# The last attention of a hybrid network: row maxima of two heads in one VectorE instruction

## The chip, the cores and the metric

The kernel runs on the eight cores of one Trainium2 chip as one program. Four cores take one image of two; up to the last stage each of the four does the same work on its image, and in the last stage each makes a quarter of the outputs. The metric is the device time in microseconds of the slowest core. The median of three runs is compared; all eight cores take part in every run.

## What is computed

The program is a chain of four layers (neighbourhood attention, a state-space scan, causal attention with a mixture of experts, causal attention with a spectral filter). Only the attention of the last layer is touched. Per image there are 4096 tokens of 128 channels and 8 heads of 16 channels:

```python
qkv = x @ w_attn
q, k, v = jnp.split(qkv, 3, axis=-1)          # 8 heads of 16 channels
att = jnp.einsum('bqhd,bkhd->bhqk', q, k) * scale
att = jnp.where(causal[None, None, :, :], att, -jnp.inf)
att = jax.nn.softmax(att, axis=-1)
out = jnp.einsum('bhqk,bkhd->bqhd', att, v).reshape(Bt, Tt, Ct)
return out @ w_proj
```

## The kernel before

`attention_pairs` (from L537) works on pairs of heads, `u` = 0 and 1, four pairs in all. The scores are made twice. A first time with queries on the partitions, 128 queries (tile `t`) against 512 keys (chunk `ck`), only to find each query's maximum: this is a **top**, made by `maximum(n)` on TensorE, one matmul (L724) for each head of the pair. A second time with keys on the partitions, with the maximum already folded into the query rows, for exp and for the product with the values.

A top puts its two score tiles into two banks of `max_ps`, a ring of three PSUM banks (`M_RING` = 3) of 512 floats. `slot(n, u)` numbers the tiles, two for each top, and one more for every block of 512 queries, where the block's maxima are transposed through the same ring (`turn`, L737, read out at L845). Tile g lies in bank g % 3. Before TensorE writes tile g it waits until tile g − 3 has been reduced (the semaphore `reduced`, L723); VectorE waits for `max_ready`, reduces a tile to one column of `part_max` (L830) and counts `reduced` up by one. On the diagonal (`ck == s`) a tile is 128, 256, 384 or 512 wide, and a second pair of matmuls (L730) adds the mask.

TensorE's order is written out at the end of its program as 288 **batches**. A batch has some tops, then the second scores of two key tiles (`score`, L696, with masks at L702 and L704 on the diagonal), then the other tops, then the product with the values for the two key tiles of the batch before (`weigh`, L747). `maxima_before` sets how many tops a batch gets. Worked out from it: 22 tops go ahead of the first batch, 230 batches have two tops (one ahead of the scores, one behind them), 31 batches have three (two ahead, one behind), one has one and 26 have none. ScalarE takes exp of the second scores (L814).

Of the kernel before, what the change touches and what calls it, by code (L numbers as in the profile page):

```python
# [21 lines left out]
ALU = mybir.AluOpType  # L22
ACT = mybir.ActivationFunctionType
AX = mybir.AxisListType.X
# [392 lines left out]
E_RING, M_RING, PW_RING, O_RING = 2, 3, 6, 4  # L417
# [121 lines left out]
def attention_pairs(nc, k, tag, scale, v_all, q0_buf, k0_buf, qk_parts, qk_dram, ctx_dram, c_heads, X, w_out):  # L539

    with ExitStack() as c:
        m = Memory(nc, c)
        exp_ps, max_ps = m.ps(f"{tag}_exp_ps", [P, E_RING, 2, CH]), m.ps(f"{tag}_max_ps", [P, M_RING, CH])
# [6 lines left out]
        part_max = m.sb(f"{tag}_part_max", [P, 2, SB, NSB])  # L550
# [20 lines left out]
        hidden_made, parts_stored, cleared, max_ready, reduced, step, split, scored, weighted, used, emitted = (  # L571
            m.sem(f"{tag}_{n}") for n in ("hidden_made", "parts_stored", "cleared", "max_ready", "reduced", "step", "split", "scored", "weighted", "used", "emitted"))
# [8 lines left out]
        def slot(n, u):  # L581
            return 2 * n + u + sum(after < n for after in turn_after)

        def turn_slot(B):
            after = next(n for n, block in turn_after.items() if block == B)
            return slot(after, 1) + 1

        @block.gpsimd
        def _(pool):
            pool.memset(hidden[:, :], NEG).then_inc(hidden_made, 1)  # L590

            for n in range(4):
                if n < 2:
                    pool.wait_ge(loaded[0][n], 192)
                pool.dma_start(qk_dram.ap()[0, n // 2, n % 2], qk_parts[n // 2][n % 2][:, :].bitcast(F32)).then_inc(parts_stored, 16)
            pool.wait_ge(parts_stored, 64)
            clear_feed(pool, q[1], kk[1], cleared)

            for _, s in BLOCKS[-NSB:]:
                pool.wait_ge(ctx_loaded[s], 32)  # L600
                cols = slice(s * CH, (s + 1) * CH)
                pool.tensor_tensor(values[:, cols], even[:, cols], odd[:, cols], ALU.add).then_inc(summed, 1)  # L602
# [81 lines left out]
        def _(pe):  # L684
# [94 lines left out]
            for n, (_, i) in enumerate(ENDS):  # L779
                after = max(after + 1, BLOCK_END[LAST[i]] // 2 + HEADS_LAG)  # L780
                ends.setdefault(min(after, BATCHES), []).append(n)
# [36 lines left out]
        @block.vector  # L818
        def _(dve):
            def small(ins, n):  # L820
                ins.then_inc(step, 1)
                dve.wait_ge(step, n)

            for n in range(TOTAL3):
                B, p, s, t, ck = tops[n]
                width = (t + 1) * P if ck == s else CH
                for u in range(2):
                    g = slot(n, u)
                    dve.wait_ge(max_ready, g + 1)
                    dve.tensor_reduce(part_max[:, u, t, ck:ck + 1], max_ps[:, g % M_RING, 0:width], AX, ALU.max).then_inc(reduced, 1)  # L830
                if t == SB - 1 and ck == s:
                    dve.wait_ge(reduced, slot(n, 1) + 1)
                    small(dve.tensor_reduce(minus[:, :, :], part_max[:, :, :, 0:s + 1], AX, ALU.max, negate=True), 2 * B + 1)
                    if B >= 2:
                        dve.wait_ge(max_ready, turn_slot(B - 2) + 1)
                    small(dve.tensor_copy(parts[:, B % 2, 0, :, :], minus[:, :, :]), 2 * B + 2)
                    dve.tensor_tensor(parts[:, B % 2, 1, :, :], minus[:, :, :], parts[:, B % 2, 0, :, :].bitcast(F32), ALU.subtract)\
                       .then_inc(split, 1)
                if n in turn_after:
                    B = turn_after[n]  # L840
                    g = turn_slot(B)
                    dve.wait_ge(max_ready, g + 1)
                    if B >= 2:
                        dve.wait_ge(placed[B % 2], 64 * (B // 2))
                    dve.tensor_copy(rows[:, B % 2, :], max_ps[0:4 * SB, g % M_RING, 0:P]).then_inc(reduced, 1)  # L845
            def spread_inverses(i):

                s = BLOCKS[LAST[i]][1]
                cols = slice(s * DEN, (s + 1) * DEN)
                dve.wait_ge(den_loaded[s], 32)  # L850
                dve.tensor_tensor(den[:, 0, cols], den[:, 0, cols], den[:, 1, cols], ALU.add).then_inc(den_summed, 1)
                dve.wait_ge(den_summed, i + 1)
                dve.reciprocal(den[:, 0, cols], den[:, 0, cols]).then_inc(inverted, 1)
                dve.wait_ge(inverted, i + 1)
                dve.tensor_tensor(spread[:, i % SPREAD_RING, :, :], heads[:, P:].unsqueeze(2).to_broadcast([P, D3, DEN]),
                                  den[:, 0, cols].unsqueeze(1).to_broadcast([P, D3, DEN]), ALU.mult).then_inc(spread_made, 1)

            dve.wait_ge(heads_loaded, 16)
            for i in range(SPREAD_RING):
                spread_inverses(i)  # L860
            for n, (kind, i) in enumerate(ENDS):
                at = slice(BLOCKS[LAST[i]][1] * CH, (BLOCKS[LAST[i]][1] + 1) * CH)
                product = max_ps[:, n % M_RING, :]
                if kind == "spread":

                    dve.wait_ge(summed, i + 1)
                    dve.wait_ge(heads_ready, n + 1)
                    dve.tensor_tensor(values[:, at], values[:, at], product, ALU.mult).then_inc(heads_read, 1)
                    if i + SPREAD_RING < NSB:
                        spread_inverses(i + SPREAD_RING)  # L870
                else:

                    dve.wait_ge(heads_ready, n + 1)
                    dve.tensor_tensor(X[:, at], X[:, at], product, ALU.add).then_inc(heads_read, 1)
# [1903 lines left out]
```

## Time and profile before

| | |
|---|---|
| median of three runs | 2724.88 us (2722.69 to 2730.05) |
| the profiled execution, its own time | 2705.98 us |
| its span, slowest core (core 5) | 2704.2 us |
| spans of the other cores | 2681.7 to 2700.7 us |
| mean granted TensorE clock of core 5 | 0.933 |
| TensorE busy | 2330.2 us, 86% |
| VectorE busy | 1985.0 us, 73% |
| ScalarE busy | 1499.2 us, 55% |

The span runs from the first to the last instruction of a core; 1.8 us of the profiled execution lie outside it. Busy shares are means over all stages. The touched stage runs from 1498.8 us (first L724) to 2374.2 us (last L845), roughly a third of the span.

### The profile page before, as it was taken

The numbers are of one execution on the slowest core, as the hardware profiler recorded it, in microseconds if no ns is written. First come the engines' busy times: TensorE is split into PE (matmuls) and PEld (weight loads), VectorE is DVE, ScalarE is ACT, GpSimd is POOL, SyncE is SP. The second block draws the span as 40 slices with busy tenths as digits, with TensorE's granted clock in tenths as the row PEclk, the third lists the DMA queues.
The fourth block names the chain that finished last, engine by engine and source line by source line (L and its number), as shares of the span: only waits on it lengthen the run. The fifth ranks groups of instructions, "written<-read, shape, count | busy, mean of one in ns | idle before, by whom it ended". The sixth has DMA issues, their size and how long they took to land. (4 is left out here: it accounts for less than half of the span.)

```text
span 2704.2 us, 38942 instructions; the slowest of 8 cores (2681.7 to 2704.2 us)
## 1 busy us (share of the span) xinstructions
PE 2330.2 (86%) x13169; PEld 1248.6 (46%) x13169; DVE 1985.0 (73%) x3774; ACT 1499.2 (55%) x2763; POOL 824.5 (30%) x610
## 2 busy tenths in 40 slices
PE   4989966778877779999889699999999999976898
PEld 3766742233333226777565333333333333323665
DVE  6767765899999977777567578788888877645443
ACT  4877853555555535667503045556666676633664
POOL 2223231988888860000346110000000000021542
PEclk9999986999999999999889579999999999987999
DMA  3000001222222200000000610000000000125551
GB/s 111 2 2 2 2 16 42 79 79 79 81 93 86 79 23 1 1 1 1 9 1 1 172 38 21 6 26 34 8 25 35 5 3 5 33 94 158 165 160 57
DMA packets 60312, 124.06 MB, mean 46 GB/s; under 512 B 10876, under 2 KB 38884, under 8 KB 54436
## 3 DMA queue, kind: packets, MB, share of 16 engines
q1 hardware_dynamic: 59396, 110.89, 13.7%
q0 software_dynamic: 720, 10.68, 1.0%
q8 instruction: 107, 1.75, 0.3%
q14 instruction: 89, 0.73, 0.1%
HBM read 94.87 MB, written 23.27 MB: 44 GB/s over the span
## 5 line engine op out<-in xcount | busy, mean ns | idle before, releaser
L830 DVE TENSOR_REDUCE l3s_part_max<-l3s_max_ps 128x1 f32<-128x512 f32 (+3 forms) x1152 | 674.4, 640 | 186.2 <-PE l3s_max_ps L724 123.3
L814 ACT ACTIVATE l3s_weights<-l3s_exp_ps 128x1024 f32<-128x1024 f32 (+1 forms) x576 | 517.8, 952 | 373.7 <-PE l3s_exp_ps L696 231.4
L2472 PE MATMUL ss_y_ps<-ss_hc,ident 128*128 128x512 f32 x512 | 264.8, 644 | 76.9 <-POOL ss_hc L2589 33.0
L2606 POOL TENSOR_TENSOR ss_drive<-ss_dx,ss_b_row 128x1024 f32<-128x1024 f32 x128 | 313.4, 2467 | 47.3 <-DVE ss_h L2651 45.6
L2651 DVE TENSOR_TENSOR_SCAN ss_h<-ss_decay,ss_state,ss_drive 128x512 f32<-128x512 f32 x256 | 312.6, 1266 | 0.0
L747 PE MATMUL l3s_out_ps<-l3s_weights,l_v_all 128*32 128x512 f32 (+3 forms) x2304 | 302.7, 588 | 0.0
L2538 ACT ACTIVATE ss_decay<-ss_delta,mb_a 128x512 f32<-128x512 f32 x256 | 174.9, 689 | 204.9 <-DVE ss_h L2651 204.8
L602 POOL TENSOR_TENSOR l_part<-l_q,l_k 128x512 f32<-128x512 f32 x8 | 10.2, 1271 | 838.5 <-DMA l_k<-l_ctx 838.5
L724 PE MATMUL l3s_max_ps<-l_k,l_q 48*128 48x512 f32 (+3 forms) x576 | 199.9, 503 | 42.6 <-DMA l_k<-l_part 21.5
L724 PE MATMUL l3s_max_ps<-l_part 48*128 48x512 f32 (+3 forms) x576 | 182.8, 461 | 16.4 <-DVE l3s_part_max L830 11.2
L2472 PEld LDWEIGHTS ss_y_ps<-ss_hc,ident 128*128 128x128 f32 x512 | 98.4, 201 | 193.7 <-issue 76.1
L724 PEld LDWEIGHTS l3s_max_ps<-l_k,l_q 48*128 48x128 f32 x576 | 88.5, 201 | 204.6 <-DVE l3s_part_max L830 158.9
L2096 ACT ACTIVATE na_prob<-na_neg,na_low 128x330 f32<-128x330 f32 x256 | 143.7, 562 | 62.7 <-DVE na_low L2152 62.7
L2152 DVE CUSTOM_DVE_ANT_0 na_neg<-na_s_ps,na_table 128x330 f32<-128x330 f32 x256 | 113.0, 499 | 68.0 <-PE na_s_ps L2024 67.8
L724 PEld LDWEIGHTS l3s_max_ps<-l_part 48*128 48x128 f32 x576 | 78.4, 185 | 181.6 <-DVE l3s_part_max L830 156.8
L1834 DVE TENSOR_TENSOR lf_w_low<-lf_w_ps,lf_w_high 128x512 bf16<-128x512 f32 x128 | 86.3, 690 | 96.1 <-ACT lf_w_high L1822 96.1
L1751 PE MATMUL lf_w_ps<-lf_toep,lf_u 128*128 128x512 f32 x384 | 130.7, 455 | 13.5 <-DMA lf_u<-stu_u_freq 10.4
L1072 DVE CUSTOM_DVE_ANT_0 l2s_prob<-l2s_score_ps,l2s_zero 128x512 f32<-128x512 f32 (+2 forms) x144 | 92.7, 647 | 55.7 <-PE l2s_score_ps L974 39.4
L1037 ACT ACTIVATE l2s_high<-l2s_turned_ps 128x512 fp32r<-128x512 f32 (+2 forms) x144 | 80.7, 560 | 89.5 <-PE l2s_out_ps L1001 84.2
L1736 POOL TENSOR_TENSOR lf_toep<-stu_toep_raw,lf_toep 128x544 fp32r<-128x544 f32 x64 | 86.8, 1358 | 136.3 <-ACT lf_toep L1807 136.0
L974 PE MATMUL l2s_score_ps<-l_k,l_q 128*128 128x512 f32 (+3 forms) x432 | 120.5, 406 | 3.3 <-POOL l2s_ones L1058 2.8
L2661 DVE TENSOR_TENSOR ss_hc<-ss_h,ss_c_ps 128x1024 f32<-128x1024 f32 x96 | 115.4, 1202 | 3.8 <-issue 1.7
(371 smaller groups left out, 4525.4 us busy)
## 6 DMA issues: line engine op xcount, KB each, us to landing
ss_b_row<-ss_rows_dram SPq DMA_DIRECT2D x32, 1024.0 KB, 4.8
stu_toep_raw<-stu_spectra SPq DMA_DIRECT2D x128, 136.0 KB, 3.2
ss_c_row<-ss_rows_dram SPq DMA_DIRECT2D x32, 256.0 KB, 4.9
l_qk<-l_part POOLq DMA_DIRECT2D x4, 2048.0 KB
stu_u_freq<-ot_u_hat SPq DMA_DIRECT2D x32, 256.0 KB, 4.2
lf_u<-stu_u_freq SPq DMA_DIRECT2D x32, 256.0 KB, 3.5
l_ctx<-l3s_out SPq DMA_DIRECT2D x128, 34.0 KB
l_part<-l_qk SPq DMA_DIRECT2D x32, 128.0 KB
```

The lines of the kernel that those rows point to most:

```text
L724: mm = pe.matmul(max_ps[:, g % M_RING, 0:width], q[p % 2][r:r + QROWS, (SB * s + t) * P:(SB * s + t + 1) * P], kk[p % 2][u][r:r + QROWS, c ...
L747: mm = pe.matmul(out_ps[r:r + 32, q0:CH], v_all[:, at:at + 32], weights[:, e % PW_RING, u, q0:CH], start=(j < 2), stop=(j >= SB * s + SB - ...
L814: act.activation(weights[:, e % PW_RING, :, q0:CH], exp_ps[:, e % E_RING, :, q0:CH], ACT.Exp, scale=scale)\
L830: dve.tensor_reduce(part_max[:, u, t, ck:ck + 1], max_ps[:, g % M_RING, 0:width], AX, ALU.max).then_inc(reduced, 1)
L974: mm = pe.matmul(out, q[a][:, rows], kk[b][:, cols], start=(i == 0), stop=(i == 2), skip_group_check=True)
L1751: mm = pe.matmul(w_ps[:, g % W_BANKS, :], u[:, un, f, par, :], toep[tn][:, s % T_RING, :, late:late + OWN_R * NK], start=(un + tn == 0), s ...
L2096: act.activation(prob[:, g % PROB_RING, :], neg[:, h, :], ACT.Exp, scale=-1.0, bias=low[:, h:h + 1], accum_out=total[:, t % RING, h:h + 1] ...
L2472: mm = pe.matmul(y_ps[:, half, :], k["ident"][:, :], hc[:, g % HC_RING, half, :], start=(n == 0), stop=(n == NST - 1), skip_group_check=True)
L2538: act.activation(decay[:, s % A_RING, :], delta[:, g // NST % 2, half, :], ACT.Exp, scale=a[:, half, g % NST:g % NST + 1])\
L2606: pool.tensor_tensor(drive[:, g % U_RING, :, :], dx[:, c % 2, :, :], row, ALU.mult).then_inc(S["driven"], 1)
L2651: dve.tensor_tensor_scan(h[:, g % H_RING, half, :], decay[:, s % A_RING, :], drive[:, g % U_RING, half, :], state[:, g % NST, half:half + ...
L2661: dve.tensor_tensor(hc[:, g % HC_RING, :, :], h[:, g % H_RING, :, :], row, ALU.mult).then_inc(S["weighed"], 1)
```

## The change

Where the first tile of a top lies in bank 0 or 1 of the ring, its second tile lies in the next bank, and one VectorE instruction now reduces both: it waits for the second tile, reads two banks, writes the two columns of `part_max` and counts `reduced` up by two. Where the first tile lies in bank 2, the second lies in bank 0, and the two tiles are reduced one by one as before. TensorE's, ScalarE's and the queues' programs are the same.

```diff
-                for u in range(2):
-                    g = slot(n, u)
-                    dve.wait_ge(max_ready, g + 1)
-                    dve.tensor_reduce(part_max[:, u, t, ck:ck + 1], max_ps[:, g % M_RING, 0:width], AX, ALU.max).then_inc(reduced, 1)
+                first = slot(n, 0) % M_RING
+                if first + 1 < M_RING:
+                    dve.wait_ge(max_ready, slot(n, 1) + 1)
+                    dve.tensor_reduce(part_max[:, :, t, ck:ck + 1], max_ps[:, first:first + 2, 0:width], AX, ALU.max).then_inc(reduced, 2)
+                else:
+                    for u in range(2):
+                        g = slot(n, u)
+                        dve.wait_ge(max_ready, g + 1)
+                        dve.tensor_reduce(part_max[:, u, t, ck:ck + 1], max_ps[:, g % M_RING, 0:width], AX, ALU.max).then_inc(reduced, 1)
```

Worked out for all 576 tops from `slot`, the first tile lies in bank 0 for 195 tops, in bank 1 for 191 and in bank 2 for 190: 386 tops are reduced by one instruction and 190 by two.

The first place is VectorE's program between two transposes of block maxima (L833 makes a block's maxima, L836 and L837 split them, L845 copies a transposed block out). Before:

```order
L830 TENSOR_REDUCE l3s_part_max<-l3s_max_ps 128x1 x4
L845 CAST l3s_rows<-l3s_max_ps 16x128
L830 TENSOR_REDUCE l3s_part_max<-l3s_max_ps 128x1 x60
L833 TENSOR_REDUCE l3s_minus<-l3s_part_max 128x8
L836 CAST l3s_parts<-l3s_minus 128x8
```

With the change, the start of the same place (L835 is the single reduction of before, L850 the copy at L845 of before):

```order
L835 TENSOR_REDUCE l3s_part_max<-l3s_max_ps 128x1 x2
L830 TENSOR_REDUCE l3s_part_max<-l3s_max_ps 128x2
L850 CAST l3s_rows<-l3s_max_ps 16x128
L830 TENSOR_REDUCE l3s_part_max<-l3s_max_ps 128x2 x2
L835 TENSOR_REDUCE l3s_part_max<-l3s_max_ps 128x1 x2
L830 TENSOR_REDUCE l3s_part_max<-l3s_max_ps 128x2 x2
```

What were sixty single reductions in a row is now a repeating group of three tops: two tops in one instruction each (128x2), then one top in two instructions (128x1 x2). A row that is shown as x2 stands for two instructions.

The second place is TensorE's program in the middle of the stage, where a batch has two tops; it reads the same before and with the change:

```order
L724 MATMUL l3s_max_ps<-l_part 128x512 x2
L696 MATMUL l3s_exp_ps<-l_part 128x512 x4
L724 MATMUL l3s_max_ps<-l_part 128x512 x2
L747 MATMUL l3s_out_ps<-l3s_weights,l_v_all 32x512 x4
L724 MATMUL l3s_max_ps<-l_part 128x512 x2
```

Each L724 row is one top: a batch has a top, four matmuls of second scores, a top, four matmuls with the values. Nothing moved on this engine.

## Rows read from the trace of the kernel before

**Rows 1.** The page: busy time by engine, and two engines in 40 slices.
```profile
PE 2330.2 (86%) x13169; PEld 1248.6 (46%) x13169; DVE 1985.0 (73%) x3774; ACT 1499.2 (55%) x2763; POOL 824.5 (30%) x610
...
PE   4989966778877779999889699999999999976898
...
DVE  6767765899999977777567578788888877645443
```

**Rows 2.** Busy time of each engine in five stretches of the span, granted clock.
```profile
core 5: us, PE busy (x) PEld busy (x) DVE busy (x) ACT busy (x) POOL busy (x), PEclk, DMA share, GB/s
500.00:1000.00 500.00, 388.23 (x815) 153.58 (x815) 463.65 (x389) 266.84 (x491) 426.37 (x175) 0.93 0.23 78
...
1498.80:1545.00 46.20, 33.56 (x88) 16.37 (x88) 28.71 (x62) 2.05 (x2) 3.26 (x5) 0.50 0.87 231
...
1545.00:1600.00 55.00, 52.84 (x251) 21.65 (x254) 36.85 (x68) 22.40 (x28) 16.58 (x5) 0.62 0.12 35
...
1600.00:2135.00 535.00, 506.49 (x3248) 204.67 (x3248) 453.22 (x827) 335.11 (x382) 0.00 (x0) 0.99 0.06 21
2135.00:2300.00 165.00, 156.77 (x1016) 60.90 (x1016) 131.75 (x236) 114.47 (x127) 0.00 (x0) 1.00 0.02 5
```

**Rows 3.** The chain of waits that ended last: its longest early piece.
```profile
2501.85 3.58 DMA lf_u<-stu_u_freq
```

**Rows 4.** Timeline at the end of the attention: last addition, next stage's first matmul.
```profile
2412.39 0.69 DVE L874 TENSOR_TENSOR X<-X,l3s_max_ps 128x512 f32<-128x512 f32 x1 [0.68 <-PE l3s_max_ps L774]
...
2416.90 5.46 PE L299 MATMUL stu_ln_mean<-X,mean_w 128*128 128x512 f32 x6 [4.55 <-PEq L118]
```

**Rows 5.** Waits from 1500 to 2370 us: total, times, longest.
```profile
PEld l3s_max_ps L724 <- DVE l3s_part_max L830: 315.6, 481, 1.7
ACT l3s_weights L814 <- PE l3s_exp_ps L696: 229.8, 196, 4.9
...
DVE l3s_part_max L830 <- PE l3s_max_ps L724: 123.3, 206, 9.0
```

**Rows 6.** Timeline of one batch: start, length, engine, line, count, wait ahead.
```profile
1901.03 0.50 PE L724 MATMUL l3s_max_ps<-l_part 48*128 48x512 f32 x2
...
1901.56 2.48 DVE L830 TENSOR_REDUCE l3s_part_max<-l3s_max_ps 128x1 f32<-128x512 f32 x4 [0.99 <-PE l3s_max_ps L724]
...
1901.84 0.96 PE L724 MATMUL l3s_max_ps<-l_part 48*128 48x512 f32 x2
...
1902.31 0.18 PEld L724 LDWEIGHTS l3s_max_ps<-l_part 48*128 48x128 f32 x1 [0.51 <-DVE l3s_part_max L830]
1902.73 0.16 PEld L747 LDWEIGHTS l3s_out_ps<-l3s_weights,l_v_all 128*32 128x32 f32 x8 [0.24 <-issue]
...
1903.72 0.19 PEld L724 LDWEIGHTS l3s_max_ps<-l_part 48*128 48x128 f32 x2 [0.84 <-DVE l3s_part_max L830]
1903.73 0.50 PE L724 MATMUL l3s_max_ps<-l_part 48*128 48x512 f32 x2
...
1904.26 1.29 DVE L830 TENSOR_REDUCE l3s_part_max<-l3s_max_ps 128x1 f32<-128x512 f32 x2 [0.21 <-PE l3s_max_ps L724]
```

**Rows 7.** The reductions of L830 by width: count, busy us, mean ns, idle ahead.
```profile
L830 DVE TENSOR_REDUCE l3s_part_max<-l3s_max_ps 128x1 f32<-128x512 f32 x960 | 603.4, 684 | 134.3 <-PE l3s_max_ps L724 123.3 <-PE l3s_max_ps L730 7.1
L830 DVE TENSOR_REDUCE l3s_part_max<-l3s_max_ps 128x1 f32<-128x384 f32 x64 | 32.7, 553 | 24.9 <-PE l3s_max_ps L730 23.3
L830 DVE TENSOR_REDUCE l3s_part_max<-l3s_max_ps 128x1 f32<-128x256 f32 x64 | 24.2, 420 | 6.1 <-PE l3s_max_ps L730 5.4
L830 DVE TENSOR_REDUCE l3s_part_max<-l3s_max_ps 128x1 f32<-128x128 f32 x64 | 15.6, 286 | 20.9 <-PE l3s_max_ps L730 20.7
```

**Rows 8.** Instructions of 1024 elements that read two banks: VectorE's and ScalarE's.
```profile
L2661 DVE TENSOR_TENSOR ss_hc<-ss_h,ss_c_ps 128x1024 f32<-128x1024 f32 x96 | 115.4, 1202 | 3.8 <-issue 1.7 <-DVE ss_h L2651 1.4
...
L814 ACT ACTIVATE l3s_weights<-l3s_exp_ps 128x1024 f32<-128x1024 f32 x482 | 468.1, 1022 | 334.7 <-PE l3s_exp_ps L696 231.4 <-PE l3s_exp_ps L704 102.9
```

**Rows 9.** Timeline: second top of the next batch, whose scores lie on the diagonal.
```profile
1905.20 0.49 PE L724 MATMUL l3s_max_ps<-l_part 48*128 48x512 f32 x2
```

## The prediction, on record before the result

> **What bounds the kernel now.** I read the page first: TensorE is busy 86% of the span and VectorE 73% [rows 1], but these are means over many stages. The table of stretches narrows it to the touched one: from 1600 to 2300 us, where most of the stage lies, TensorE shows about 95% busy, VectorE 453 of 535 and then 132 of 165 us, and the clock is granted almost fully, 0.99 and 1.00, the level of 2.4 GHz [rows 2]. So neither engine is plainly free. The chain of waits shows as its longest early piece one at 2501.85 us [rows 3], behind this stage, so it says nothing here; but the next stage's first matmul starts 4.5 us after the attention's last addition [rows 4], so the stages follow each other and every microsecond of this one counts in the end.
>
> The list of waits names both directions: TensorE's weight loads of L724 sit idle 315.6 us until VectorE's reduction, and VectorE idles 123.3 us until L724 [rows 5]. When each of two engines waits for the other, the time is set by a loop that runs through both, and the busy shares don't show its length. The timeline of one batch does [rows 6]. Counting from the batch's first pair of score matmuls (1901.03):
>
> - both matmuls of the first top start at 0, side by side; the first reduction starts at 0.53
> - a reduction takes 0.684 [rows 7], so the first ends at 0.53 + 0.69 = 1.22; four take 2.48, so they start every (2.48 − 0.68) / 3 = 0.60
> - the second top's second tile lies in the bank of the first top's first tile (three banks); its load starts at 1902.31, that is 1.28, 0.06 behind that reduction's end
> - the value matmuls start at 1902.73 = 1.70, and the next batch at 1903.73 = 2.70.
>
> The loop is 0.53 + 0.69 + 0.06 + 0.42 + 1.00 = 2.70 us: one matmul, **one** reduction, one refill, the value matmuls. VectorE's four reductions end at 1.56 + 2.48 = 1904.04 and the next starts at 1904.26: it has 0.21 us to spare in each batch. The wait of 0.84 us in front of the next batch, put down to VectorE [rows 6], is not one: the reduction that frees that bank is the third, which starts at 0.53 + 2 × 0.60 = 1.73 and ends at 2.42, 0.28 before the start. There the loads wait for the value matmuls ahead of them. Part of the 315.6 us is of this kind.
>
> **What the change costs.** It removes 386 of 1152 reductions and adds nothing elsewhere. What it alters is when a bank comes free: with a merged reduction the first bank is released with the second.
>
> The trace of before has no reduction of 1024 elements. By width, reductions take 286, 420, 553 and 684 ns [rows 7], 133 for each 128 elements, so 684 + 4 × 133 = 1216 ns, and a VectorE instruction that reads 1024 elements of PSUM takes 1202 [rows 8]. I take 1.22. The bounds: 1.02, ScalarE's mean for 1024 elements over two banks [rows 8], since no row of VectorE shows 1024 elements in less; and 2 × 0.684 = 1.37, if nothing is saved. On VectorE itself a pair costs 2 × 0.60 = 1.20 of its time, a merged one about 1.22 − 0.08 = 1.14 (0.08 is how far one reduction's record overlaps the next, 0.68 − 0.60). So the gain is 0.06 us a pair and the loss for whoever waits for the first bank 1.22 − 0.69 = 0.53.
>
> The Trainium skill, "Perfetto Trace Analysis", section "Optimizing Scalar/DVE Operations", says that larger grouped operations help throughput if the engine is saturated, and that where VectorE is not saturated but causes bubbles on others, breaking instructions up may let work finish sooner. By the first half the sum would be a gain, by the second a loss; this trace, with 0.21 us of slack a batch, is the second case.
>
> Tops repeat as merged (M), merged, single (S), so batches of two tops come as MS, MM, SM: from `slot` I count 76, 79 and 75.
>
> - **MM, MS**: the loop holds 1.22 instead of 0.69: 2.70 + 0.53 = 3.23.
> - **SM**: the loop itself stays 2.70. But its second top's tiles are complete at 1.28 + 0.53 = 1.81, the merged reduction runs to 3.03, and the next batch's second tile needs the first of those banks: 3.09 instead of 2.70. The next batch is an MS, whose merged reduction waits for that tile: +0.39 there. Behind MM the same delay falls on a batch that starts with a single one, whose chain takes the first tile, which is on time; I cost it at nothing, hidden by the 1.28 that its own refill takes anyway.
>
> Sum: 79 × 0.53 = 41.9; 76 × (0.53 + 0.39) = 69.9; 75 × 0. The 31 batches of three tops refill twice in a row, each refill behind a reduction of which two in three are merged: between 0.53 and 1.06, I take 0.8: 24.8. The 22 tops ahead, about 7 times merged behind merged, where a refill of 0.5 is laid open, partly in the stretch that waits for data: 3. Together 140.
>
> Off this come three covers. In 64 batches the scores lie on the diagonal and TensorE comes to the second top late by itself, at 1905.20 − 1903.73 = 1.47 instead of 1.28 [rows 9]: 64 × 2/3 × 0.19 = 8. Of the tops 128 in 576 are diagonal, 320 wide on average, so that a merged one adds 0.33 and not 0.53: 0.22 × 155 × 0.2 = 7. In the stage's first 100 us the granted clock is 0.50 and then 0.62 [rows 2], so much of it at the level of 1.2 GHz; TensorE's own steps are longer there and cover some: 5. That leaves **+120 us**. ScalarE doesn't come into it: it waits for scores 229.8 us already [rows 5].
>
> The profiled execution would go from 2705.98 to 2826. The median of the runs shown is 18.9 us above it; on that scale I predict 2724.9 + 120 = **2845 us**, 4.4% slower.
>
> **The rivals.**
>
> *VectorE is the bound after all.* For it: 123 us of VectorE's idle time are small against its busy time, and its four reductions fill 2.48 of 2.70 us. Then each merged pair gains 0.06: 386 × 0.06 = 23, 2702 us. Against: the 0.21 us of slack. It decides if the refill were not in the loop. Chance 0.05. The skill's section named above gives about 125 ns of access overhead for a VectorE instruction on PSUM; by that page the gain would be 386 × 0.125 = 48 us, an estimate, and 2677 us; the 0.60 us from start to start in this trace, against 0.53 for 512 elements at its own slope, bears out 0.07 at most. Of the 0.05, 0.01 is for this larger gain.
>
> *The later release is hidden anyway.* For it: a second tile is refilled while TensorE could still have other work, and a diagonal batch shows such cover. Then the 0.06 and the delays about cancel, 2725 us. Against: in TensorE's order nothing stands between the refill and the value matmuls, and the row at 1902.31 waits 0.51 us for VectorE [rows 6]. Chance 0.04.
>
> *The clock falls.* With longer waits TensorE's busy share in the loop falls from 95% to some 2.65/3.2, 82%; in the scan stage a share of 388 in 500 goes with a clock of 0.93 [rows 2]. At 0.93 an eighth of the batches would run at half clock, where the 0.53 + 0.42 + 1.00 = 1.95 us of the loop that are TensorE's double: 261 / 8 × 1.95 = 64 more, 2909 us. Against: most of the stage's waits are short and evenly spread. Chance 0.06.
>
> *The change reaches less than it says.* The listing of the order shows it at two tops in three throughout; nothing is left of this one.
>
> **How the numbers follow.** The forecast has 0.85. Its own range comes from the unknown reduction: at 1.37 the 155 batches that start merged lose 0.15 more, the delay behind SM and the three-top batches too, about (155 + 75 + 31) × 0.15 = 39, so 2884; at 1.02 they lose 0.20 less, −52, so 2793. Values near 1.2 are far likelier than either end, but the covers and the three-top batches are estimates of some 15 us each. The range **2795 to 2890** leaves out the faster and the equal case and most of the clock's: about 2 in 10 with the forecast's own tails. A change within 0.3%, 8 us, is about what a measurement of this kernel can't tell from none. Chances: faster 0.05, same 0.04, slower 0.91.
>
> **What would show it.** Right: 386 reductions of 1024 elements (and narrower) at about 1.2 us; the middle of the stage with batches of about 2.7, 3.2 and 3.6 us in turn; VectorE's busy time in the stage lower by some 386 × (1.37 − 1.22) = 58 us and yet its idle time for L724 up from 123 us by over 100; the stage's end, last L845, near 2494 us instead of 2374; all other stages of equal length. Wrong: a merged reduction that takes far from 1.2 us, a granted clock under 0.97 between 1600 us and the stage's end, or refills that no longer stand ahead of the value matmuls because TensorE is late for another reason.

## The result, and the profile after

| | before | after |
|---|---|---|
| median of four runs each | 2727.47 us (2722.69 to 2739.59) | 2944.20 us (2939.44 to 2964.83) |
| ratio, with its 95% interval | | 1.0782 (1.0733 to 1.0830) |
| the profiled execution, its own time | 2705.98 us | 2941.6 us |
| its span, slowest core | 2704.2 us (core 5) | 2939.8 us (core 4) |
| mean granted TensorE clock, core 5 | 0.933 | 0.890 |

Some executions of any of these kernels run longer, at a lower clock on the cores of one die or of both; they are in the medians and their ranges, but not in the ratios, and the profiles are of others.

The kernel became 7.8% slower, some 217 us. I had predicted 120, with 2890 us as the upper end: the direction was right, the size was not.

The page answers to [rows 1]: busy time by engine, then two engines and TensorE's granted clock in 40 slices of 73.5 us each.

```profile
PE 2477.4 (84%) x13155; PEld 1295.6 (44%) x13169; DVE 1979.3 (67%) x3388; ACT 1502.1 (51%) x2763; POOL 825.4 (28%) x610
...
PE   5989957877877799998868888888888888877898
...
DVE  6767765999999677756655555576667666646443
PEclk9999977999989999998965666798989899988889
```

VectorE has 386 instructions fewer and its busy time is hardly lower, while TensorE, whose program did not change, is busy 147 us longer (each on its slowest core). The same matmuls taking longer points to a lower clock, and the last row shows where: six slices from the start of the stage on, the 21st to the 26th, stand at 0.5 to 0.7.

To see how much each part of the stage lost, it is cut at the same instructions in both kernels, tops 0, 22 and 186 and the last one, so that every stretch holds the same work. The first stretch is what goes ahead of the first batch; the second, the **early part**, holds all batches of three tops; the third, the **late part**, has batches of two. These are the stretches of core 5, before the change:

```profile
core 5: us, PE busy (x) PEld busy (x) DVE busy (x) ACT busy (x) POOL busy (x), PEclk, DMA share, GB/s
1498.83:1537.67 38.84, 26.59 (x68) 13.25 (x68) 23.23 (x51) 0.00 (x0) 2.37 (x4) 0.50 0.89 218
1537.67:1791.30 253.63, 236.55 (x1335) 95.36 (x1334) 199.15 (x370) 133.19 (x151) 17.48 (x5) 0.88 0.08 26
1791.30:2371.40 580.10, 553.74 (x3651) 220.89 (x3649) 471.91 (x855) 388.54 (x441) 3.83 (x3) 0.99 0.06 21
```

And the same three stretches of the changed kernel, on the same core:

```profile
1500.99:1543.54 42.55, 26.21 (x67) 11.19 (x67) 22.83 (x36) 0.00 (x0) 2.37 (x4) 0.50 0.89 224
1543.54:1890.96 347.42, 301.70 (x1335) 113.58 (x1335) 203.84 (x258) 133.80 (x151) 17.48 (x5) 0.66 0.05 16
1890.96:2590.95 699.99, 612.85 (x3651) 238.19 (x3649) 465.40 (x595) 390.24 (x442) 3.80 (x3) 0.95 0.05 17
```

The loss is 3.7 + 93.8 + 119.9 = 217.4 us. That the medians lie as far apart is partly chance: the profiled executions differ by 236 us, the spans of core 5 by 228, of which 9 us lie behind the stage and 2 ahead of it. Cut at the same instructions on all eight cores, up to the last L845 (L850 with the change), the stage loses 224 us on average, so core 5 is no exception. The early part lost 37% of its length and the late part 21%. The early part's clock fell from 0.88 to 0.66, the late part's from 0.99 to 0.95. Eight value matmuls in the early part show the lower level, 1.2 GHz, directly: 1.93 us here, 1.07 us in the late part.

```profile
1705.27 1.93 PE L747 MATMUL l3s_out_ps<-l3s_weights,l_v_all 128*32 128x512 f32 x8
```

In the late part the timeline of three batches (start, length, engine, line, count, wait ahead) answers to [rows 6]. They start at 2225.76, 2228.46 and 2232.23, and the next at 2235.68: an SM batch of 2.70 us, an MS batch of 3.77 and an MM batch of 3.45, whose second top lies on the diagonal (M stands for a merged top, S for one with single reductions). L830 is the merged reduction, L835 the single one.

```profile
2226.29 1.29 DVE L835 TENSOR_REDUCE l3s_part_max<-l3s_max_ps 128x1 f32<-128x512 f32 x2
...
2227.64 1.23 DVE L830 TENSOR_REDUCE l3s_part_max<-l3s_max_ps 128x2 f32<-128x1024 f32 x1
2228.46 0.18 PEld L724 LDWEIGHTS l3s_max_ps<-l_k,l_q 48*128 48x128 f32 x1 [0.84 <-DVE l3s_part_max L835]
...
2228.92 0.18 PEld L724 LDWEIGHTS l3s_max_ps<-l_k,l_q 48*128 48x128 f32 x1 [0.28 <-DVE l3s_part_max L830]
...
2229.53 1.23 DVE L830 TENSOR_REDUCE l3s_part_max<-l3s_max_ps 128x2 f32<-128x1024 f32 x1 [0.66 <-PE l3s_max_ps L724]
...
2230.67 1.36 DVE L835 TENSOR_REDUCE l3s_part_max<-l3s_max_ps 128x1 f32<-128x512 f32 x2
2230.81 0.18 PEld L724 LDWEIGHTS l3s_max_ps<-l_k,l_q 48*128 48x128 f32 x1 [1.35 <-DVE l3s_part_max L830]
...
2231.23 0.16 PEld L747 LDWEIGHTS l3s_out_ps<-l3s_weights,l_v_all 128*32 128x32 f32 x8 [0.24 <-issue]
...
2232.23 0.51 PE L724 MATMUL l3s_max_ps<-l_k,l_q 48*128 48x512 f32 x2
...
2232.87 1.23 DVE L830 TENSOR_REDUCE l3s_part_max<-l3s_max_ps 128x2 f32<-128x1024 f32 x1 [0.84 <-PE l3s_max_ps L724]
...
2235.68 0.50 PE L724 MATMUL l3s_max_ps<-l_k,l_q 48*128 48x512 f32 x2
```

The SM batch's merged reduction runs from 2227.64 to 2228.87, so the MS batch behind it gets its second tile's bank at 2228.92, 0.46 us into the batch; its own merged reduction, which needs that tile, cannot start before 2229.53. The bank that this one frees is refilled at 2230.81, after 1.35 us of waiting, and the value matmuls come behind it. That is the predicted chain, link by link.

The reductions by form (count, busy us, mean ns, idle ahead) answer to [rows 7]:

```profile
L830 DVE TENSOR_REDUCE l3s_part_max<-l3s_max_ps 128x2 f32<-128x1024 f32 x318 | 389.8, 1226 | 248.8 <-PE l3s_max_ps L724 232.1 <-PE l3s_max_ps L730 14.3
L835 DVE TENSOR_REDUCE l3s_part_max<-l3s_max_ps 128x1 f32<-128x512 f32 x324 | 213.2, 686 | 60.3 <-PE l3s_max_ps L724 44.4 <-PE l3s_max_ps L730 11.6
```

A merged reduction over 1024 elements takes 1226 ns, where 1.22 us was taken. The waits of the stage (total, times, longest) answer to [rows 5]:

```profile
PEld l3s_max_ps L724 <- DVE l3s_part_max L830: 302.8, 344, 1.9
DVE l3s_part_max L830 <- PE l3s_max_ps L724: 232.1, 249, 6.1
...
PEld l3s_max_ps L724 <- DVE l3s_part_max L835: 117.1, 169, 5.8
```

The waits of the loads were 315.6 us before and are 302.8 + 117.1 = 419.9; VectorE's for L724 were 123.3 and are 232.1 + 44.4 = 276.5 (the 44.4 stand in the row of L835 above). Both sides wait longer, as in a loop that has become longer.

### The profile page after: what moved, and what is told of

Same layout as the page of the kernel before. It is cut to its first block and busy times, and to the rows that moved or that the text cites. A ratio compares the mean times of both kernels' runs of the same rounds, so it can differ in the third digit from the quotient of the medians.

```text
span 2939.8 us, 38928 instructions; the slowest of 8 cores (2901.1 to 2939.8 us)
## 1 busy us (share of the span) xinstructions
PE 2477.4 (84%) x13155; PEld 1295.6 (44%) x13169; DVE 1979.3 (67%) x3388; ACT 1502.1 (51%) x2763; POOL 825.4 (28%) x610
## 5 line engine op out<-in xcount | busy, mean ns | idle before, releaser
L830 DVE TENSOR_REDUCE l3s_part_max<-l3s_max_ps 128x2 f32<-128x1024 f32 (+3 forms) x386 | 437.7, 1134 | 331.1 <-PE l3s_max_ps L724 234.6
L747 PE MATMUL l3s_out_ps<-l3s_weights,l_v_all 128*32 128x512 f32 (+3 forms) x2304 | 346.8, 667 | 0.0
L724 PE MATMUL l3s_max_ps<-l_k,l_q 48*128 48x512 f32 (+3 forms) x576 | 244.8, 563 | 88.8 <-DVE l3s_part_max L830 61.0
L835 DVE TENSOR_REDUCE l3s_part_max<-l3s_max_ps 128x1 f32<-128x512 f32 (+3 forms) x380 | 233.7, 645 | 84.9 <-PE l3s_max_ps L724 48.2
L724 PE MATMUL l3s_max_ps<-l_part 48*128 48x512 f32 (+3 forms) x576 | 224.3, 495 | 64.5 <-DVE l3s_part_max L830 59.2
L724 PEld LDWEIGHTS l3s_max_ps<-l_k,l_q 48*128 48x128 f32 x576 | 105.6, 229 | 299.8 <-DVE l3s_part_max L830 159.1
L724 PEld LDWEIGHTS l3s_max_ps<-l_part 48*128 48x128 f32 x576 | 96.3, 201 | 265.6 <-DVE l3s_part_max L830 143.9
L1756 PE MATMUL lf_w_ps<-lf_toep,lf_u 128*128 128x512 f32 x384 | 140.0, 483 | 15.1 <-POOL lf_toep L1741 15.1
L696 PE MATMUL l3s_exp_ps<-l_q,l_k 64*128 64x512 f32 (+3 forms) x576 | 146.1, 500 | 0.8 <-ACT l3s_weights L814 0.8
```

What stands on the lines that cost most here:

```text
L696: mm = pe.matmul(exp_ps[:, e % E_RING, u, q0:CH], kk[p % 2][u][rows, j * P:(j + 1) * P], q[p % 2][rows, s * CH + q0:(s + 1) * CH], start=T ...
L724: mm = pe.matmul(max_ps[:, g % M_RING, 0:width], q[p % 2][r:r + QROWS, (SB * s + t) * P:(SB * s + t + 1) * P], kk[p % 2][u][r:r + QROWS, c ...
L747: mm = pe.matmul(out_ps[r:r + 32, q0:CH], v_all[:, at:at + 32], weights[:, e % PW_RING, u, q0:CH], start=(j < 2), stop=(j >= SB * s + SB - ...
L830: dve.tensor_reduce(part_max[:, :, t, ck:ck + 1], max_ps[:, first:first + 2, 0:width], AX, ALU.max).then_inc(reduced, 2)
L1756: mm = pe.matmul(w_ps[:, g % W_BANKS, :], u[:, un, f, par, :], toep[tn][:, s % T_RING, :, late:late + OWN_R * NK], start=(un + tn == 0), s ...
```

## The experiments

Matmuls that are issued twice in some of these kernels write the same values again. The kernel before ran at 2706.7 to 2709.5 us in these sessions, 0.7% below the session of the result, so ratios are compared, and "scaled" is a ratio times 2727.5. Batch lengths are means over all cores' batches of two tops in the late part at full clock, diagonal ones included, worked out from the starts of L724 in the trace, good to some 0.02 us; in the full change MM is 3.36 us (2.76 before), MS 3.69 (2.82) and SM 2.82 (2.72).

**Late release alone.** Two single reductions, but both banks released together behind the second:

```diff
-    dve.wait_ge(max_ready, slot(n, 1) + 1)
-    dve.tensor_reduce(part_max[:, :, t, ck:ck + 1], max_ps[:, first:first + 2, 0:width], AX, ALU.max).then_inc(reduced, 2)
+    for u in range(2):
+        dve.wait_ge(max_ready, slot(n, u) + 1)
+        ins = dve.tensor_reduce(part_max[:, u, t, ck:ck + 1], max_ps[:, first + u, 0:width], AX, ALU.max)
+    ins.then_inc(reduced, 2)
```

> Where the change merges two reductions, two single ones stand again, but only the second counts the ring's semaphore, by two: both banks come free together, as with the change, and no instruction is wider than 512. Theory, the first bank's late release: the second single reduction ends 0.60 + 0.69 = 1.29 us after the first one's start, the merged one after 1.22, so the loop is another 0.07 longer in most of 261 batches: 10 to 25 us over the change's 2944, that is 2950 to 2975. Rival, the wide instruction or its start behind the second tile costs the time: both are gone, so near the kernel before, 2720 to 2750.

Measured: 2881.5 us, ratio 1.0593 (1.0480 to 1.0706), scaled 2889. The expectation missed: this kernel pays about three quarters of the loss by the ratios, and 141.4 of 217.4 us in the three stretches of core 5. The rival, near the kernel before, is refuted. Its batches show the reason: MM +0.54 us, SM +0.00, and MS +0.57 in place of +0.87. In the timeline of one of its MS batches (L831 are the reductions with late release, L837 the others):

```profile
2163.10 0.18 PEld L724 LDWEIGHTS l3s_max_ps<-l_k,l_q 48*128 48x128 f32 x1 [0.84 <-DVE l3s_part_max L837]
2163.47 0.18 PEld L724 LDWEIGHTS l3s_max_ps<-l_k,l_q 48*128 48x128 f32 x1 [0.18 <-DVE l3s_part_max L831]
...
2163.64 1.29 DVE L831 TENSOR_REDUCE l3s_part_max<-l3s_max_ps 128x1 f32<-128x512 f32 x2 [0.22 <-PE l3s_max_ps L724]
...
2164.98 0.18 PEld L724 LDWEIGHTS l3s_max_ps<-l_k,l_q 48*128 48x128 f32 x1 [0.98 <-DVE l3s_part_max L831]
```

The second tile is late here too (0.37 us), but the first reduction starts 0.54 us into the batch, since it does not need that tile; the merged one above started 1.07 us into it. So the change costs in two ways: the first bank is **released late**, and the merged reduction **starts late**, when the second tile is there. This kernel has the first alone. An MM batch pays for the late start too, but little: its merged reduction above starts 0.64 us into the batch, at 2232.87, where a single one starts at 0.53. The clock of the late-release kernel, 0.77 in the early part, also fell less:

```profile
1533.02:1844.08 311.06, 268.25 (x1335) 103.35 (x1335) 209.69 (x370) 133.81 (x151) 17.48 (x5) 0.77 0.06 18
1844.08:2506.33 662.25, 589.38 (x3651) 231.61 (x3649) 478.48 (x854) 390.48 (x442) 3.81 (x3) 0.97 0.06 18
```

**The merge at one of the two places in a batch.** First only at the 174 merged tops behind the scores (`behind` is the set of tops that a batch makes there), then only at the 212 ahead of them:

```diff
-                if first + 1 < M_RING:
+                if first + 1 < M_RING and n in behind:
```

> Only tops that stand behind the scores of their batch are merged (174 of the 386); those ahead of the scores, whose first bank the refill waits for, are reduced one by one. Theory: the loop of matmul, one reduction, refill, value matmuls is untouched; the next batch's second tile comes up to 0.39 us late, hidden behind its first: 0 to 25 us over before, 2725 to 2755. Rival, each merged instruction costs its share wherever it stands: 174/386 of 217, about 98 us, 2825.

Measured: median 2753.18 us, four runs from 2742.86 to 2839.16. The two that count towards a ratio, 2742.86 and 2743.57, lie 36 us above the 2707.5 of the kernel before, scaled 2763; for so few there is no interval. Batches: MM 0.00, MS +0.09, SM +0.10. The rival, 98 us, is refuted; the time lies within the theory's range as it stands, and scaled some 8 us above it. The early part's clock is a little lower here too, 0.86 on core 5.

```diff
-                if first + 1 < M_RING:
+                if first + 1 < M_RING and n not in behind:
```

> The other half of e4: only tops that stand ahead of the scores of their batch, and those ahead of the first batch, are merged (212 of 386). Theory, the loop: 155 batches of two tops and 20 of three start merged, each 0.53 us longer at full clock, about 95 us, and the clock takes 20 to 70 more: 2820 to 2890. Rival, every merged instruction costs its share: 212/386 of 217, 119 us, 2845; with e4 measured this cannot be told apart by the sum alone but by the batches: by the theory those that start single stay at 2.7 us, by the rival all grow.

Measured: 2881.44 us, ratio 1.0575 (1.0469 to 1.0680), and MM +0.58, MS +0.55, SM −0.01. Only batches that begin with a merged top grow, as the theory said, and the time, scaled 2884, lies in its range. MS grows by as much as with the late release alone: with no merged reduction behind the scores of SM, nothing is handed on to it.

```profile
1532.29:1870.46 338.17, 300.64 (x1335) 112.53 (x1335) 202.00 (x304) 134.14 (x151) 17.51 (x5) 0.66 0.04 15
```

It also has the low clock in the early part, 0.66. The merge ahead of the scores lengthens the waits, and the clock goes with them.

**The merge in the late part alone**, to see whether the late loss comes from a clock that the early part has left low:

```diff
-                if first + 1 < M_RING:
+                if first + 1 < M_RING and n >= 186:
```

> Tops from number 186 on are merged (259 of 386), all behind the part of the stage with three tops in some batches. With the full change this part ran from 83 to 85 us for every 48 tops at a clock of 0.88 to 0.96, against 66 to 70 before. Theory, the clock falls by what TensorE does in the stretch itself: about the same again, +115 to +130, 2840 to 2860. Rival, the clock is still low there because it fell in the first part: here it stays at 1.00 and 48 tops take about 79 us, +95 to +110, 2820 to 2838.

Measured: 2839.62 us, ratio 1.0456 (1.0351 to 1.0561), scaled 2852. That is in the theory's range, but the interval, 2823 to 2880 us, holds the rival's as well; the stretches decide:

```profile
1531.07:1785.66 254.59, 237.46 (x1335) 95.63 (x1334) 198.96 (x370) 133.24 (x151) 17.48 (x5) 0.88 0.08 26
1785.66:2482.47 696.81, 609.93 (x3651) 237.91 (x3649) 465.49 (x596) 390.15 (x442) 3.80 (x3) 0.95 0.05 17
```

The early part is as before (253.63 us at 0.88) and the late one as in the full change (699.99 at 0.95). The late clock falls to 0.95 behind an early part that ran as before, so the rival fails: what a stretch loses is settled within the stretch.

**TensorE kept busy in its waits.** If the rest of the loss is the clock, useless matmuls in TensorE's waits should give it back. The first form issues each batch's second scores twice, once on the changed kernel and once, for control, on the kernel before:

```diff
-            for u in range(2):
+            for u in (0, 1, 0, 1):
```

> The changed kernel, with each second-score matmul of L696 issued twice into the same bank (the repeat writes the same values). Theory, clock: of the 217 us lost, about 120 are the longer loop at full clock, and the other 90 to 100 are stretches at half clock that TensorE's longer gaps bring. The repeats fill 0.47 us of the 1.0 us gap ahead of the refill and lengthen no chain there; the granted clock from 1600 to 2000 us goes back above 0.9 and the time to 2840 to 2880. Rival, the loss is all in the loop (batches of three tops cost more than I took) and the clock follows it: the repeats give nothing back or cost time, 2940 to 3000.

> Control: the kernel before with the same repeats. The second top would start at 0.81 and its refill at 1.28 us of the batch; the repeats end at 1.28. Theory: the loop keeps its 2.70 us, and the half-clock stretch at the stage's start may get shorter: 2705 to 2735. Rival, TensorE's work is itself the bound in the loop: 0.47 us in each of 288 batches, 135 us, 2860.

Measured: changed 2903.36 us, ratio 1.0685 (1.0557 to 1.0812); control 2730.54, ratio 1.0051 (1.0008 to 1.0094). The control cost 14 us by the ratio, scaled 2741, some 6 us above its range and far from its rival; the changed kernel gained too little. In its early part the clock rose only to 0.88, in the late part to 1.00, and yet the late part is no shorter than the 699.99 us of the change: what the clock gave back, the repeats took, mostly in the SM batches, which are 0.26 us longer with them:

```profile
1540.39:1852.43 312.04, 275.01 (x1623) 124.86 (x1623) 199.06 (x258) 134.53 (x151) 17.50 (x5) 0.88 0.05 18
1852.43:2552.72 700.29, 658.27 (x4489) 301.94 (x4489) 465.50 (x596) 393.47 (x441) 3.82 (x3) 1.00 0.06 17
```

Next, matmuls that nobody reads were put between the 22 tops that go ahead, which run at 0.50; on the changed kernel together with the scores twice, on the kernel before alone:

```diff
+            def warm(count):
+                for i in range(count):
+                    pe.matmul(exp_ps[:, 0, i % 2, :], k["ident"][:, :], v_all[:, 0:CH], start=True, stop=True)
+
+            warm(10)
...
-            maxima(0, before[0])
+            for n in range(before[0]):
+                maxima(n, n + 1)
+                if n == 11:
+                    warm(6)
+                for u in range(2):
+                    pe.matmul(exp_ps[:, 1, u, :], q[0][u * HB:u * HB + QROWS, 0:P], kk[0][u][u * HB:u * HB + QROWS, 0:CH],
+                              start=True, stop=True)
```

> The change with the repeats of e2, and with TensorE kept at work through the stage's start: 10 matmuls of constants ahead of the first data, 6 ahead of the second data, and two repeated-operand matmuls behind each of the 22 tops ahead of the first batch, all into banks that the scores overwrite later. Theory, clock: what e2 left at 0.78 to 0.87 between tops 22 and 186 comes up to 0.95 and more, 324 us there become about 290; 2850 to 2875. Rival, the loss of that part is the loop of three-top batches at any clock: it stays near 320 us and the time near e2's 2903.

> The kernel before with the same matmuls at the stage's start, and no repeats of scores. Theory, clock: the stage's first 100 us, granted 0.50 and 0.62 before, run at more; tops 0 to 66 take 95 to 105 us instead of 106 to 115: 2700 to 2722, faster than before. Rival, that part waits for data and for VectorE, or the extra matmuls cost what the clock gives: 2722 to 2740.

Measured: changed 2915.61 us, ratio 1.0735 (1.0552 to 1.0918); before 2722.96, ratio 1.0033 (0.9991 to 1.0074). Both missed, and both times lie near what the rivals said. For the changed kernel that does not bear its rival out, which wanted the loss at any clock: the clock of its early part did not come up, it stayed at 0.85 (320.07 us). On the kernel before the first stretch of core 5 rose from 0.50 to 0.64, but its early part came out at 0.83 and 265 us, so nothing was won. The scores twice do not fill the wait between the two tops that a three-top batch has ahead of its scores. So the last pair fills that one too, with the matmuls of the batch's own first scores (`rehearse` issues them, twice over), on the changed kernel and on the kernel before with all the same extra matmuls:

```diff
-                    maxima(before[i], half)
+                    if half - before[i] == 2:
+                        maxima(before[i], half - 1)
+                        rehearse(2 * i)
+                        maxima(half - 1, half)
+                    else:
+                        maxima(before[i], half)
```

> e8, and in the batches with three tops the first score's matmuls of the batch are issued a first time, twice over, between the two leading tops, where the merged ring makes TensorE wait longest. Theory, the early part lost about 42 us to the loop and 50 to the clock: the clock between tops 22 and 186 rises above 0.9, and that part takes 40 to 50 us more than in e11, which has the same extra matmuls; the whole stage 135 to 155 more than in e11. Rival, the loop of the three-top batches costs most of the 95 us at any clock: the part takes 70 to 95 us more than in e11 though its clock is up.

> Control for e10: the kernel before with all of its extra matmuls (stage's start, scores twice, first score between two leading tops). Theory: they lie in gaps or cost little, as in the controls before (ratios 1.005 and 1.003): 1.000 to 1.020, 2707 to 2765, at a clock of 0.95 or more from top 66 on. Rival, in three-top batches they lie on the loop: 31 x 0.5 to 0.9 us, up to 30 us more, ratio 1.02 to 1.03.

Measured: changed 2878.66 us, ratio 1.0621 (1.0562 to 1.0680); before 2726.44, ratio 1.0080 (1.0050 to 1.0109). The three stretches of core 5 with the change:

```profile
1501.85:1545.66 43.81, 37.75 (x124) 18.22 (x125) 23.14 (x36) 0.00 (x0) 2.36 (x5) 0.62 0.89 243
1545.66:1842.74 297.08, 266.93 (x1749) 125.63 (x1745) 198.54 (x258) 134.19 (x151) 17.41 (x5) 0.96 0.05 15
1842.74:2541.95 699.21, 656.87 (x4489) 301.37 (x4489) 465.70 (x596) 393.14 (x441) 3.83 (x3) 1.00 0.05 17
```

And without it:

```profile
1494.15:1533.37 39.22, 36.53 (x125) 19.93 (x125) 23.46 (x51) 0.00 (x0) 1.70 (x4) 0.64 0.91 224
1533.37:1785.10 251.73, 246.73 (x1748) 122.86 (x1745) 199.37 (x370) 134.01 (x151) 17.49 (x5) 0.97 0.08 25
1785.10:2383.34 598.24, 593.51 (x4491) 292.25 (x4489) 471.85 (x855) 392.50 (x441) 3.84 (x3) 1.00 0.06 20
```

Now the clock is nearly equal on both sides, and the change costs 4.6 + 45.4 + 101.0 = **151 us**, within the 135 to 155 that the theory gave; the mean over the eight cores is 152. With the extra matmuls the changed kernel's early part does more work than the plain one's and ends 50 us sooner: of its loss of 93.8 us, 48.4 were the clock. The late part's 119.9 against 101.0 leaves 19 more. That holds if the extra matmuls cost both kernels the same there, and they nearly do: they lengthen the control's late part by 18 us (598.24 against 580.10), and at full clock the changed kernel's MM, MS and SM batches by 0.01, 0.04 and 0.27 us, which makes 20 us for the 59, 66 and 62 of the late part.

## Why the prediction was wrong in size

The change costs in two ways, then: about 151 us through the loop, and some 66 us through TensorE's clock, 217.4 − 151.0. The forecast of 120 lacks 31 of the first and all of the second; with the loop at 151 and no loss of clock the time would have been 2876 us on its scale, inside its range. The steps one by one:

- **A loop through one matmul, one reduction, one refill and the value matmuls: right.** VectorE waits longer than before, and TensorE's value matmuls still stand behind the refill.
- **A merged reduction of 1.22 us: right**, 1226 ns.
- **MM +0.53, MS +0.92, SM 0: nearly right.** +0.59, +0.87 and +0.10. That makes 79 × 0.59 + 76 × 0.87 + 75 × 0.10 = 120 us, where 41.9 + 69.9 = 111.8 were taken. The SM batch with its 0.10 was costed at nothing; the merge behind the scores alone shows +0.10 there as well, and what SM hands on to MS is the difference between +0.87 and +0.57.
- **Gross sum 140: close**, 151 at equal clock, of which 120 are these batches and 31 the rest, where 24.8 + 3 were taken; the three-top batches alone grew by +0.95 (MMS), +0.88 (MSM) and +0.68 us (SMM) at equal clock, where 0.8 was taken.
- **Covers of 20 us: failed.** The sum at equal clock lies above the gross sum, so nothing is left of them. In part they are there: MM batches with a diagonal top or diagonal scores grow by 0.55 to 0.57 us where full ones grow by 0.67. But a full one grows by more than the 0.53 taken, for its late start, and SM batches with diagonal scores grow by 0.29. That MM as a whole came near 0.53 is in part luck.
- **"The clock falls" at a chance of 0.06, outside the sum and the range: this is the step that failed.** Its price, 64 us, was near the 66 measured, but by luck. The prediction had named a granted clock under 0.97 as a sign that it was wrong, and it is 0.66 and 0.95. The argument against it, waits that are short and evenly spread, was no reason: the waits for a merged reduction are 1.9 us at most, and the granted clock fell. The busy share, for which it forecast 82%, came out at 88% in the late part (612.85 of 699.99) and 87% in the early one (301.70 of 347.42), but these hold matmuls that take longer at the lower clock; before's busy time over a stretch lengthened by the loop alone, an estimate, gives 553.74 / (580.10 + 101.0) = 81% and 236.55 / (253.63 + 45.4) = 79%, near the forecast. And the clock did not fall evenly, as an eighth of the batches: nearly three quarters of the loss lie in the early part, whose clock of 0.88 was the lowest of the large stretches before, and which the table of stretches had shown already at 0.62 for its start [rows 2].
- **VectorE's busy time down by 58 us: failed.** The reductions of the whole stage are busy 672.63 us where they were 680.55. The 58 took the records of two single reductions as 1.37 us, but two in a row are busy 1.29 us (rows with x2 above) and a merged one 1.23, which would make 23 us; that it is 8 stays open.
- **Last L845 near 2494 us:** 2600.96 us on core 4, its copy now at L850. **Other stages of equal length:** nearly; behind the stage core 5 takes 341.6 us where it took 332.8, with a granted clock of 0.90 in place of 0.97 in its last 202 us. Cores 4 to 7 have 0.88 to 0.90 from 2730 to 2900 us, cores 0 to 3 have 0.96 to 0.99. No experiment was aimed at this 9 us.

The Trainium skill, "Perfetto Trace Analysis", section "Optimizing Scalar/DVE Operations", which had been weighed by its two halves, holds here in its second: breaking instructions up, that is the kernel before, lets work finish sooner: 2.76 us for an MM batch in place of 3.36. The Trainium skill, "TensorE: Matmul & The Clock Gate", section "A second HAM failure mode: psum-queue depth-cycling", tells of a kernel that cycles through PSUM banks in each iteration and whose clock switches between its two levels because TensorE idles for short times between groups of matmuls. This trace agrees: a ring of three banks, waits of 0.3 to 1.4 us in the batches shown, and a mean clock of 0.66 that became 0.96 when the waits were filled.

What stays open is why the early part falls to 0.66 and the late part only to 0.95 when TensorE is busy 87% and 88% of them, or 79% and 81% by the estimate above. That filling the wait between the two leading tops of a three-top batch raised the early clock from 0.85 to 0.96 shows that those waits take part in it, not which property of them. No variant with merged reductions beat the kernel before.

## What to carry to other kernels

An instruction that reads two buffers of a ring releases the first with the second and starts when the second is there; where the ring is short and another engine waits for the first buffer, it lengthens the loop by both, even if it is cheaper on its own engine. When a change adds waits to TensorE, price the same stage at the lower clock and let the range hold that price, above all in a stretch whose granted clock is already below 1 before the change. To split a loss between waiting and clock, fill TensorE's waits with useless matmuls in both kernels and compare stretch by stretch.

## What the runs showed of the hardware

VectorE's maximum over 1024 elements in two banks costs 1226 ns, near the line of the single ones (286, 420, 553 and 684 ns [rows 7]), which gives 1216; merging a pair saves its engine 0.06 us (1.23 against 1.29). Two stretches with nearly the same busy share of TensorE, 87 and 88%, were granted 0.66 and 0.95; with the waits filled they were granted 0.96 and 1.00. With the waits filled in the kernel before, TensorE ran at a granted clock of 1.00 on all eight cores at once and was busy over 99% of the time; the first and the last core from 1800 to 2360 us, with the columns of the stretches above:

```profile
1800.00:2360.00 560.00, 555.61 (x4197) 274.31 (x4195) 452.93 (x816) 367.08 (x413) 2.56 (x2) 1.00 0.06 19
...
1800.00:2360.00 560.00, 555.34 (x4196) 274.05 (x4194) 451.78 (x814) 366.86 (x411) 2.58 (x2) 1.00 0.06 19
```
